# A four-layer kernel: layer 0's adapters loaded in two parts, its second x chunk by itself, and w1(0) rounded ahead of h

### Which function is being tuned?

```python
def l0(x, ids, W, bias, A_all, B_all):
    h = einsum('bsd,brd->bsr', x, A_all[ids])
    return einsum('bsd,od->bso', x, W) + bias + einsum('bsr,bor->bso', h, B_all[ids])
def l1(x, ids, W_all):
    return einsum('bsi,boi->bso', x, W_all[ids])
def l2(x, length, conv_w):            # x * sigmoid(conv over tokens of a masked mean)
    mask = arange(T)[None, :] < length[:, None]
    y = einsum('bet,bt->be', x, mask) / length[:, None]
    return x * sigmoid(conv1d(y, conv_w))[:, :, None]
def l3(x, W, bias, A_all, B_all, scales, ids):
    low = einsum('bsi,bri->bsr', x, A_all[ids])
    return einsum('bsi,oi->bso', x, W) + bias + scales[ids] * einsum('bsr,bor->bso', low, B_all[ids])
x = x + l0(x, ...); x = x + l1(x, ...); x = x + l2(x, ...); x = x + l3(x, ...)
```

### Which lines change?

- Layer 0's adapters get buffers of their own. A is loaded for each batch (128 rows x 64 columns), and of B only the 64 rows that the batch uses, two batches into one 128-row tile. The hi of B is then one copy for each pair of batches, and the lo one VectorE operation for each pair over 128 rows, with a per-row factor (`minus_lower`, -1 on 16 rows of each half, 0 elsewhere).
- x2 and x4 lie in the B buffer; w1(1) takes group 0's x buffers and w1(2) group 1's; w1(1) and w3 are loaded earlier.
- The second x chunk of group 0 is one transfer of 256 KB, rounded and split as a whole, its weight in halves; its matmuls go over all 512 tokens. w0 chunks 2 and 3 are separate transfers, with the rest of x between them.
- Lengths, convolution taps and layer 0's bias are loaded as rows by ScalarE's queue instead of by three GpSimd transfers, and spread over the partitions by two small TensorE operations (`spread_rows`) and a copy.
- w1(0) is rounded and split ahead of h of group 0, and the orders of ScalarE and VectorE after that are moved; h of layer 3 is split between the two halves of w1.

```diff
-        w1_raw = [w1_own[0], *(x_raw[g][:, :, :, :].rearrange("p b c s -> p b (c s)") for g in (1, 0)), w0_raw]
+        w1_raw = [w1_own[0], *(x_raw[g][:, :, :, :].rearrange("p b c s -> p b (c s)") for g in (0, 1)), w0_raw]
...
-        ab0_raw = [rows_in(w3_raw, 0), rows_in(w3_raw, 1), rows_in(w3_raw, 2), ab0_own[:, :], rows_in(x_raw[0], 0),
-                   rows_in(w0_raw, 0), rows_in(w0_raw, 1), rows_in(w0_raw, 2)]
...
-        x2 = [ab0_own[:, 0:D], w3_raw[:, 0, :]]
-        x4 = [w3_raw[:, 2 + k, :] for k in range(2)]
+        a0_raw, b0_raw = sb("a0_raw", [P, B, C * R]), sb("b0_raw", [P, B // 2, D])
+
+        x2, x4 = [b0_raw[:, k, :] for k in (0, 1)], [b0_raw[:, k, :] for k in (2, 3)]
...
+        ps_low, ps_spread = bank[6], bank[5][:, 0:TAPS + B + C]
...
             def load_ab0(b):
                 which = sp.value_load(ids[0:1, 0, b:b + 1], min_val=0, max_val=ab0.shape[0] - 1)
-                if b == 4:
-                    sp.wait_ge(x_half_lo_ready, 4)
-                    sp.wait_ge(x_lo_ready, 2)
-                if b == 5:
-                    sp.wait_ge(w0_lo_ready, C)
-                sp.dma_start(ab0_raw[b], ab0[bass.ds(which, 1), :, :].rearrange("b p n -> (b p) n")).then_inc(ab0_loaded[b], DMA)
+                sp.dma_start(a0_raw[:, b, :], ab0[bass.ds(which, 1), :, A_COLS].rearrange("b p n -> (b p) n")).then_inc(a0_loaded[b], DMA)
+                sp.dma_start(b0_raw[rows_of(b), b // 2, :], ab0[bass.ds(which, 1), rows_of(b), B_COLS].rearrange("b p n -> (b p) n")).then_inc(b0_loaded[b // 2], DMA)
...
                 if b == 1:
-                    sp.wait_ge(x_lo_ready, 2 + C)
+                    sp.wait_ge(x_half_lo_ready, 2)
+                    sp.wait_ge(x_lo_ready, C - 1)
                 if b == 2:
-                    sp.wait_ge(a0_lo_ready, 5)
-                    sp.wait_ge(b0_lo_ready, 5)
+                    sp.wait_ge(x_lo_ready, 2 * C - 1)
                 if b == 3:
-                    sp.wait_ge(a0_lo_ready, B)
-                    sp.wait_ge(b0_lo_ready, B)
+                    sp.wait_ge(w0_half_lo_ready, 2)
+                    sp.wait_ge(w0_lo_ready, C)
...
-            load_x_chunks(0, 1, PAIRS[0], x_first_loaded[0])
-            load_x_chunks(0, 1, PAIRS[1], x_first_loaded[1])
+            for k in range(2):
+                load_x_chunks(0, 1, PAIRS[k], x_first_loaded[k])
             sp.dma_start(w0_raw[:, 0, HALVES[0]], w0T[:, HALVES[0]]).then_inc(w0_loaded[0], DMA)
             load_chunk(w0_raw, w0T, 1, w0_loaded)
-            for k in range(2):
-                load_x_chunks(1, C, PAIRS[k], x_rest_loaded[k])
-            sp.dma_start(half_of(w0_raw, 1), w0T[:, 2 * D:].rearrange("p (c n) -> p c n", c=2)).then_inc(w0_loaded[2], DMA)
+            load_x_chunks(1, 2, slice(0, GROUP), x_second_loaded)
+            load_chunk(w0_raw, w0T, 2, w0_loaded)
+            load_x_chunks(2, C, slice(0, GROUP), x_rest_loaded)
+            load_chunk(w0_raw, w0T, 3, w0_loaded)
...
             load_w1(0)
+            load_w1(1)
             for b in range(GROUP, B):
                 load_ab0(b)
-            load_w1(1)
-            sp.wait_ge(a0_lo_ready, 3)
-            sp.wait_ge(b0_lo_ready, 3)
             for c in range(C):
                 load_chunk(w3_raw, w3T, c, w3_loaded)
             load_ab3(0)
...
-            pool.dma_start(conv_taps[:, :], conv_w.partition_broadcast(P)).then_inc(taps_and_lengths_loaded, DMA)
-            pool.dma_start(length_int[:, :], len_dram.partition_broadcast(P)).then_inc(taps_and_lengths_loaded, DMA)
-            pool.dma_start(bias0_cols[:, :], bias0.rearrange("o (c p) -> p (o c)", p=P), allow_slow_non_contiguous=True).then_inc(bias0_loaded, DMA)
...
+            def raise_w0_halves(c):
+
+                act.wait_ge((w0_first_loaded, w0_loaded[1])[c], DMA)
+                nc.scalar.copy(w0_hi[:, c, HALVES[1]], w0_raw[:, c, HALVES[1]]).then_inc(w0_half_hi_ready, 1)
+                act.wait_ge(w0_plus_i, c + 1)
+                nc.scalar.copy(w0_hi[:, c, HALVES[0]], w0_raw[:, c, HALVES[0]]).then_inc(w0_hi_ready, 1)
...
+            def raise_b0(pair):
+                act.wait_ge(b0_loaded[pair], 2 * DMA)
+                nc.scalar.copy(b0_cat[:, pair, :], b0_raw[:, pair, :]).then_inc(b0_hi_ready, 1)
...
-            raise_w0_first()
-            raise_w0(1)
-            raise_x_half()
+            act.dma_start(lengths_int[:, :], len_dram[:, :]).then_inc(lengths_loaded, DMA)
+            act.dma_start(row[:, 0:TAPS], conv_w[:, :]).then_inc(taps_and_bias0_loaded, DMA)
+            act.dma_start(bias0_rows, bias0.rearrange("o (c p) -> (o c) p", p=P)).then_inc(taps_and_bias0_loaded, DMA)
+            for c in range(2):
+                raise_w0_halves(c)
+            raise_w0(2)
             for c in range(2, C):
                 raise_x(0, c)
-            for c in range(2, C):
-                raise_w0(c)
+            raise_w0(3)
             for c in range(C):
                 raise_x(1, c)
             for b in range(GROUP):
                 raise_a0(b)
-            for b in range(GROUP):
-                raise_b0(b)
-            raise_h0(0)
+            for pair in range(2):
+                raise_b0(pair)
             for half in range(2):
                 raise_w1(0, half)
+            raise_h0(0)
             for b in range(GROUP, B):
                 raise_a0(b)
+            for pair in range(2, 4):
+                raise_b0(pair)
             for oc in range(C):
                 raise_x1T(0, oc)
-            for b in range(GROUP, B):
-                raise_b0(b)
             for half in range(2):
                 raise_w1(1, half)
-            for c in range(C - 1):
+            for c in range(C):
                 raise_w3(c)
+            raise_b3(0)
             raise_h0(1)
-            raise_w3(C - 1)
-            raise_b3(0)
             copy_x2(0)
...
+            def raise_x_second():
+                dve.wait_ge(x_second_loaded, DMA)
+                nc.vector.tensor_copy(by_batch(x_hi[0], 1), x_chunk(0, 1)).then_inc(x_second_hi_ready, 1)
+
+            def lower_w0_half(c):
+                dve.wait_ge(w0_half_hi_ready, c + 1)
+                subtract(w0_lo[:, c, HALVES[1]], w0_raw[:, c, HALVES[1]], w0_hi[:, c, HALVES[1]]).then_inc(w0_half_lo_ready, 1)
+
+            def lower_w0_other_half(c):
+                dve.wait_ge(w0_hi_ready, c + 1)
+                subtract(w0_lo[:, c, HALVES[0]], w0_raw[:, c, HALVES[0]], w0_hi[:, c, HALVES[0]]).then_inc(w0_lo_ready, 1)
...
-                first = 2 * G * (b % 2)
-                b_lo = b0_cat[first:first + R, b // 2, :]
-                dve.wait_ge(b0_hi_ready, b + 1)
-                subtract(b_lo, ab0_raw[b][first:first + R, B_COLS], b_lo).then_inc(b0_lo_ready, 1)
+                subtract(a[:, :, 3, :], a0_raw[:, b, :].rearrange("p (c r) -> p c r", c=C), a[:, :, 2, :]).then_inc(a0_lo_ready, 1)
+
+            def lower_b0(pair):
+
+                dve.wait_ge(b0_hi_ready, pair + 1)
+                dve.wait_ge(minus_lower_step, 3)
+                nc.vector.scalar_tensor_tensor(out=b0_cat[:, pair, :], in0=b0_cat[:, pair, :].bitcast(F32), scalar=minus_lower[:, :],
+                                               in1=b0_raw[:, pair, :], op0=ALU.mult, op1=ALU.add).then_inc(b0_lo_ready, 1)
...
             nc.vector.memset(zero[:, :], 0.0).then_inc(zero_ready, 1)
+            nc.vector.memset(ones[:, :], 1.0).then_inc(ones_ready, 1)
             nc.vector.memset(h0_cat[:, 0:P].bitcast(F32), 0.0).then_inc(warm_up_ready, 1)
             nc.vector.memset(h0_cat[:, P:].bitcast(F32), 0.0).then_inc(h0_zeroed, 1)
-            raise_x_half(0, 0)
-            lower_x_half(0, 0)
-            raise_x_half(0, 1)
-            lower_w0_first(HALVES[1], w0_first_hi_ready, w0_first_lo_ready)
-            lower_x_half(0, 1)
-            lower_w0_first(HALVES[0], w0_hi_ready, w0_lo_ready)
-            raise_x_half(1, 0)
-            lower_x_half(1, 0)
-            lower_w0(1)
-            lower_x_half(1, 1)
+            nc.vector.memset(minus_lower[:, :], 0.0).then_inc(minus_lower_step, 1)
+            dve.wait_ge(minus_lower_step, 1)
+            for side in range(2):
+                nc.vector.memset(minus_lower[2 * G * side:2 * G * side + R, :], -1.0).then_inc(minus_lower_step, 1)
+            raise_x_half(0)
+            lower_x_half(0)
+            raise_x_half(1)
+            lower_w0_half(0)
+            lower_x_half(1)
+            dve.wait_ge(lengths_loaded, DMA)
+            nc.vector.tensor_copy(row[:, TAPS:], lengths_int[:, :]).then_inc(row_ready, 1)
+            lower_w0_other_half(0)
+            raise_x_second()
+            lower_x(0, 1)
+            lower_w0_half(1)
+            lower_w0_other_half(1)
+            dve.wait_ge(spread_done, 1)
+            nc.vector.tensor_copy(spread[:, :], ps_spread).then_inc(spread_ready, 1)
+            lower_w0(2)
             for c in range(2, C):
                 lower_x(0, c)
-            for c in range(2, C):
-                lower_w0(c)
```

(166 more changed lines are left out.)

23 lines of the change are left out of this document (4 added, 19 removed).

### Where does the old version spend its time?

How to read it: one execution, slowest core, us unless ns; L and a number is a source line. 1 busy time by engine, 2 the same in 40 slices (tenths; PEclk the granted TensorE clock), 3 DMA queues, 4 the chain that set the end, 5 groups by cost and what they waited for, 6 DMA issues and landing times. The chain is left out here.

```text
span 95.7 us, 1622 instructions
## 1 busy us (share of the span) xinstructions
PE 88.3 (92%) x481; PEld 73.2 (76%) x481; DVE 74.9 (78%) x133; ACT 55.7 (58%) x102; POOL 41.6 (43%) x58
## 2 busy tenths in 40 slices
PE   5994999999999999799999999998999999999940
PEld 4782978889888988586888887885886887888820
DVE  2433969999799999999999989999399796707730
ACT  6112759914999999969547646653486633244200
POOL 2021392230276306049999908500399895200000
PEclk9999999999999999999999999999999999999999
DMA  1779999999950199999803870269914231200203
GB/s 42 224 176 402 393 398 403 315 402 395 386 209 10 53 313 197 397 406 423 326 8 130 255 286 0 106 164 311 389 53 124 87 89 57 110 0 7 110 0 110
DMA packets 8942, 19.78 MB, mean 207 GB/s; under 512 B 998, under 2 KB 2534, under 8 KB 8934
## 3 DMA queue, kind: packets, MB, share of 16 engines
q1 hardware_dynamic: 8688, 19.54, 58.1%
q0 software_dynamic: 96, 0.01, 0.4%
q10 hardware_dynamic: 150, 0.13, 0.4%
HBM read 17.58 MB, written 2.10 MB: 206 GB/s over the span
## 5 line engine op out<-in xcount | busy, mean ns | idle before, releaser
L453 DVE TENSOR_TENSOR w_lo<-w_raw,w_hi 128x1024 fp32r<-128x1024 f32 (+2 forms) x17 | 16.4, 972 | 1.5 <-ACT w_hi L318 0.7
L453 DVE TENSOR_TENSOR x_lo<-x_raw,x_hi 128x1024 fp32r<-128x1024 f32 (+2 forms) x18 | 15.3, 875 | 1.1 <-ACT x_hi L307 0.7
L268 POOL TENSOR_TENSOR w_raw<-w_raw,identity_halo 128x256 f32<-128x256 f32 x8 | 10.3, 1296 | 8.1 <-DMA w_raw<-w1T_dram 8.0
L784 PE MATMUL bank<-w_hi,x2T_hi 128*128 128x512 f32 x32 | 13.0, 405 | 0.0
L785 PE MATMUL bank<-w_lo,x2T_hi 128*128 128x512 f32 x32 | 12.6, 395 | 0.0
L268 POOL TENSOR_TENSOR x_raw<-x_raw,identity_halo 128x256 f32<-128x256 f32 x8 | 7.1, 900 | 10.1 <-DMA x_raw<-w1T_dram 10.1
L254 POOL TENSOR_TENSOR a_scaled<-ab_raw 128x64 f32<-128x64 f32 x8 | 6.5, 818 | 10.8 <-DMA ab_raw<-ab_dram 10.7
L385 ACT CAST x2T_hi<-bank 128x512 fp32r<-128x512 f32 x8 | 4.7, 588 | 8.4 <-PE bank L764 8.4
L791 PE MATMUL bank<-w_hi,x2T_lo 128*128 128x512 f32 x32 | 8.8, 395 | 0.0
L453 DVE TENSOR_TENSOR x2T_lo<-bank,x2T_hi 128x512 fp32r<-128x512 f32 x8 | 5.5, 686 | 3.7 <-ACT x2T_hi L385 3.7
L332 ACT CAST w_hi<-w_raw 128x1024 fp32r<-128x1024 f32 x8 | 8.3, 1049 | 0.0
(11 more groups left out here) (111 smaller groups left out, 224.4 us busy)
## 6 DMA issues: line engine op xcount, KB each, us to landing
w_raw<-w1T_dram SPq DMA_DIRECT2D x8, 512.0 KB, 7.0
x_raw<-w1T_dram SPq DMA_DIRECT2D x8, 512.0 KB, 6.5
ab_raw<-ab_dram SPq DMA_DIRECT2D x8, 288.5 KB, 4.8
out_dram<-w_raw SPq DMA_DIRECT2D x7, 256.0 KB, 2.0
w_raw<-ab_dram SPq DMA_DIRECT2D x6, 288.0 KB, 7.3
x_raw<-xT_dram SPq DMA_DIRECT2D x2, 512.0 KB, 8.2
w_raw<-w3T_dram SPq DMA_DIRECT2D x4, 256.0 KB, 7.5
x_raw<-xT_dram SPq DMA_DIRECT2D x2, 384.0 KB, 5.8
```

Source lines behind the costliest of these rows:

```text
L268: nc.gpsimd.tensor_tensor(d, d, identity.unsqueeze(1).broadcast_to([P, 2, P]), ALU.add).then_inc(w1_plus_i, 1)
L453: return nc.vector.tensor_tensor(out_, full, hi.bitcast(F32), ALU.subtract)
L784: nc.tensor.matmul(ps, hi[:, tokens(c)], w3_hi[:, c, :], start=(c == 0), stop=False)
```

### How long did it take before?

| | before |
|---|---|
| median of 3 runs | 97.92 us (97.86 to 98.18) |
| profiled execution, its own time | 97.57 us |
| its span in the profile | 95.7 us |
| TensorE busy (PE) | 88.3 us, 92% |
| weight loads (PEld) | 73.2 us, 76% |
| VectorE busy (DVE) | 74.9 us, 78% |
| ScalarE busy (ACT) | 55.7 us, 58% |
| GpSimd busy (POOL) | 41.6 us, 43% |
| bytes moved | 19.78 MB, mean 207 GB/s |
| in the stretch from 6 to 12 us | 364 GB/s, DMA engines busy throughout; PE busy 4.61 of 6 us |
| starts of 128x512 matmuls in an unbroken row (timeline) | 0.23 us apart |
| VectorE and ScalarE busy from 30 to 40 us | 9.66 and 9.85 of 10 us |
| granted TensorE clock | full speed in all 40 slices |

### What was expected?

The prediction took TensorE, busy for 92% of the span, to bound the kernel, so only its idle time could change. It summed 0.7 + 0.4 + 0.3 - 0.1 = 1.3 us gained, to 96.6 us, range 95.8 to 97.7 us.

### Faster or slower?

Slower: a run takes 2.4% more time than it did.

| | before | after |
|---|---|---|
| median | 97.89 us (96.96 to 98.18, 4 runs) | 99.67 us (99.42 to 100.96, 4 runs) |
| ratio | | 1.0235, 95% interval 1.0176 to 1.0295 |
| profiled execution, its own time | 97.57 us | 99.42 us |
| its span | 95.7 us | 96.3 us |
| its time minus its span | 1.9 us | 3.1 us |

The change made the kernel slower by 1.8 us. The two profiled executions, 1.85 us apart, split this into 0.6 us inside the span and 1.25 us outside it, which no row of a trace covers.

The account below looks back on a forecast made before the run.

Parts of the forecast that it names:

- The second x chunk: Layer 0: second chunk starts near 8.9 us, the next near 11.7 us instead of 12.41 us; 0.7 us gained.
- Less VectorE work for B: VectorE's B splits fall from 6.5 us to 3 us; 0.4 us of the 0.5 us wait for x1T_lo goes.
- h of layer 3 split earlier: Layer 3: with h split earlier, 0.3 us of the 0.5 us wait for h_cat goes.
- w1(0) ahead of h of group 0: Group 0's h was ready 1.2 us before its use; w1(0) uses up nearly all of that, costing 0.1 us.
- strongest counter-case: Loads late in VectorE's and ScalarE's fixed orders each hold TensorE about a microsecond; ends near 98.4 us; chance of slower 0.09.

### Why was the prediction wrong?

**What decided the outcome.** The prediction was a gain of 1.3 us, to 96.6 us; measured was a loss of 1.8 us, to 99.67 us. The change moved 1.1 MB less and took 2.5 us of work off VectorE, and lost more than that was worth by the order in which VectorE and ScalarE take their work. TensorE waited 2.4 us at 24.8 us for h of group 0, because VectorE split w1(0) for 2.75 us ahead of it. With h alone put back ahead of w1(0) the wait moved on: 2.0 us for x1T_lo, which stood behind the adapters of group 1. With both orders put back and every load as changed, the kernel took 95.57 us against 97.12 us of the kernel before, ratio 0.983 (0.974 to 0.991). So inside the span, and with the loads as changed, the orders are what kept the kernel from being faster: its span of 96.3 us fell to 93.0 to 94.3 us in the four executions, where the kernel before has 94.7 to 96.2 us. Of the 2.5 us by which the span fell, to a median of 93.8 us, the move of h alone brought 0.6 us, since the wait for x1T_lo lay hidden behind the wait for h. Of the measured 1.8 us only 0.6 us are the span's; the other 1.25 us, by the two profiled executions, lie outside it, and their cause stays open.

**The second x chunk, forecast as 0.7 us gained: the size was met, in part by luck.** TensorE began the third chunk at 11.69 us instead of 12.41 us. Its two parts were off and cancelled: the second chunk's x was cast at 7.33 us and its matmuls began at 8.04 us, not at the 8.3 us and 8.9 us forecast, and then the third chunk waited 0.62 us for its own x, which the forecast left out.

**Less VectorE work for B, forecast as 6.5 us down to 3 us and 0.4 us gained at x1T_lo: the work was sized right, the gain was not there.** The four splits of 128 rows took 1.80 and 1.42 us, 3.2 us together. The 0.5 us wait for x1T_lo was gone in the changed kernel and came to 0.4 us where the orders were put back, so of the forecast 0.4 us only 0.1 us is left there: the wait depends on when TensorE comes.

**h of layer 3 split earlier, forecast as 0.3 us: 0.1 us in the changed kernel.** The wait for it fell from 0.5 us to 0.4 us in the changed kernel; with both orders back none of 0.2 us or more was left.

**The step that failed: w1(0) ahead of h of group 0, priced at 0.1 us.** The forecast said that w1(0) would use up nearly all of the 1.2 us between h and its use, and took 0.1 us for it, without a duration for that work. The trace of the kernel before has it:
```profile
24.66 2.81 DVE L453 TENSOR_TENSOR w_lo<-w_raw,w_hi 128x1024 fp32r<-128x1024 f32 x2 [0.49 <-ACT w_hi L332]
```
The work put ahead takes VectorE 2.3 to 2.8 us, twice the slack, which alone makes a wait of more than 1 us. Two more things added to it. VectorE was not free earlier, but came to this place at 23.5 us, against 23.3 us before: x of group 1 was cast from 15.54 us on instead of 13.86 us, VectorE waited 2.2 us for it instead of 0.7 us, and this ate the 1.7 us that the shorter B splits of group 0 saved. And TensorE, 0.7 us faster in the first stage, came for h sooner, at 24.8 instead of 25.4 us, so a gain upstream took slack away downstream. The order alone was enough: put into the kernel before with nothing else changed, it made a wait of 1.2 us and a time of 98.57 us against 97.12 us, ratio 1.016 (1.008 to 1.023).

**A cost that the forecast did not see: x1T behind the adapters of group 1.** The prediction named no price for that part of the diff. It showed with a wait of 2.0 us as soon as h was moved. In 1.33 us of that time ScalarE waited for the adapters' loads, which the change had put behind w1(1), so that this cost comes, by these rows, of the order and the late loads together; putting x1T first removed it.

**Why x came late.** From 12 to 20 us the transfers ran at 262 GB/s instead of 374 GB/s with the DMA engines busy for 93% of that time. The page counts 2,078 packets under 512 B instead of 998; eight A loads of 128 rows with 256 B each make 1,024 of them, spread over the loads of both groups. SyncE also issued the adapters 1.8 us apart, two transfers for each batch, and w1(0) at 15.14 us instead of 11.48 us. With the adapters' loads held back until x had landed, x got 1.1 us of its 1.7 us back, in one execution; the remainder belongs to other changes of the loads, among them the 512 B and 1 KB pieces of x where there were pieces of 1.5 KB, which were not tried apart.

The Trainium skill, "DMA: Bandwidth & Descriptors", section "Why small descriptors are slow (HBM only)", states a fixed overhead for each packet, 27% for one of 256 B. The trace agrees in direction: the rate of that stretch fell by 30%, in a mix in which only a part of the packets was that small, and with other loads changed too.

The same page of the Trainium skill, "DMA: Bandwidth & Descriptors", section "Rules for kernel authors", advises one transfer of 128 partitions instead of two to disjoint partition halves. Here B is loaded in two such halves, one for each of two batches; their issue on SyncE took 0.48 us each, and no run here joined them.

**The risk was named, but too cheaply.** The prediction's strongest counter-case held that w1(0) ahead of h might hold TensorE up for a microsecond and end near 98.4 us. The wait was 2.4 us, and 1.25 us outside the span came on top, which no part of the prediction foresaw.

### What carries over to other kernels?

When work is moved ahead of a result in a full in-order engine, compare the duration of the moved work with the slack from result to use, and shorten the slack by what the change gains upstream; here 2.75 us went ahead of a result with 1.2 us to spare. Moving one such item may only uncover the next in the same queue, so read the whole order up to the next use by TensorE before judging it. Fewer bytes are not an earlier landing: the change moved 1.1 MB less in 1,212 packets more, and x of group 1, issued ahead of the adapters, landed 1.7 us later.

### What did the runs show of the hardware?

Time minus span is not constant for a program: 1.74 to 1.92 us in all 47 executions of the kernel before and its variants, but 2.40 to 3.36 us in 13 of 29 executions of the changed kernel and its four variants. In the eight profiled executions the two long cases had 3 packets in one instruction queue within the span, the others 4; that is a correlation, not a cause. A difference of about a microsecond between two programs should be compared by spans too before an instruction is blamed for it.

In some executions with a long wait the granted clock falls behind it. In the profiled execution with h alone put back, TensorE stood still for 2.0 us until 30.79 us and went on at the full granted clock, the level of 2.4 GHz; from 31.6 to 35.0 us the granted clock was 0.50, the level of 1.2 GHz:
```profile
31.13 0.39 PE L727 MATMUL bank<-x_lo,w_hi 128*128 128x512 f32 x1
31.36 0.43 PE L728 MATMUL bank<-x_hi,w_lo 128*128 128x512 f32 x1
...
32.01 0.63 PE L727 MATMUL bank<-x_lo,w_hi 128*128 128x512 f32 x1
32.44 0.63 PE L728 MATMUL bank<-x_hi,w_lo 128*128 128x512 f32 x1
```
Eight matmuls started 0.43 us apart instead of 0.23 us, 1.6 us in all, and the span was 97.4 us where the executions at a clock of 0.99 or more have a median of 95.6 us. Two of the four executions of the changed kernel ran at a mean granted clock of 0.98 too, with spans of 97.0 and 97.6 us, the other two at 1.00 with 96.2 and 96.3 us; with both orders back none was below 0.999. That the wait brings the lower clock is not shown, as executions with the same order of work kept the full clock, and two of ten of the kernel before with its rows on ScalarE's queue ran at 0.98 as well.
